# A four-layer transformer kernel on one core: MLP items moved among the slots, the PSUM banks assigned by another account, the rope cosines taken from SBUF

### What does this kernel compute?

```python
for layer in range(4):                     # heads: 16 of 8, 64, 64, 8 columns
    h = ln(x) * (1 + scale1) + shift1      # scale and shift: projections of a condition
    x = x + attention(q(h), k(h), v(h)) @ W_o + b_o      # layer 1: q and k with rope
    h = ln(x) * (1 + scale2) + shift2
    x = x + attention(q(h), k(ctx), v(ctx)) @ W_o2 + b_o2
    h = ln(x) * (1 + scale3) + shift3
    x = x + gelu(h @ W1 + b1) @ W2 + b2    # layer 2: (a * gelu(gate)) @ W2
```

### What does the change do?

The MLP items of layers 0 and 3 that fall in a narrow slot are no longer split: both up products run in one slot, four GELUs of 256 columns read PSUM with the bias, and the down product follows one slot later. The last layer's second MLP item moves from slots 125, 126 and 128 to 128 (up) and 131 (down), its third from 129 and 130 to 132 and 134; the fourth keeps 133 and 134. Slot 127 holds the last scores. In every slot the turn of the narrow heads back (`turn_back8`) stands ahead of the product of probabilities and values (`apply_probs8`). For the last pair and item VectorE, not ScalarE, copies the heads. The cosine product of rope reads the SBUF copy `unrotated` instead of PSUM, and the bank is free with that copy. The normalization subtracts the mean and multiplies in one pass, without the two small operations that made an offset. Bank places come from an account of TensorE, ScalarE and VectorE with other constants.

```diff
-def up_slot(i, half=0):
-    at = attention_out_slot(i - PAIRS) + (3 if GLU[layer_of(i)] else 2)
-    return at + half if in_halves(i) else at
...
-def in_halves(i):
-    at = attention_out_slot(i - PAIRS) + 2
-    return not GLU[layer_of(i)] and at in QUAD and is_narrow(QUAD[at][0])
...
+TAIL_UP = {ITEMS - 3: SLOTS, ITEMS - 2: SLOTS + 4, ITEMS - 1: SLOTS + 5}
+TAIL_DOWN = {ITEMS - 3: SLOTS + 3, ITEMS - 2: SLOTS + 6, ITEMS - 1: SLOTS + 6}
...
+def up_slot(i):
+    return TAIL_UP.get(i, attention_out_slot(i - PAIRS) + (3 if GLU[layer_of(i)] else 2))
...
 def down_slot(i):
-    return up_slot(i, 1) + (2 if in_halves(i) else 1)
+    return TAIL_DOWN.get(i, up_slot(i) + 1)
...
 def shared(n):
 
-    return n in NARROW_NO and not any(half == 1 or not in_halves(i) for i, half in ups_at(n - 1))
+    return n in NARROW_NO and not ups_at(n - 1)
...
-LENGTH = {"mod": 1.2, "heads": 1.0, "heads8": 0.55, "turned": 0.3, "back8": 0.25, "ctx": 0.3, "ctx_norm": 0.3, "ctx_proj": 0.45,
-          "norm": 0.25, "qk": 0.87, "qk8": 0.87, "back": 0.45, "o8": 0.25, "v": 0.43, "v8": 0.45, "out": 1.8, "up": 0.9}
-TAKEN = {"mod": 1.5, "heads": 1.0, "heads8": 0.8, "turned": 1.2, "back8": 0.8, "ctx": 0.6, "ctx_norm": 0.8, "ctx_proj": 0.8,
-         "norm": 1.0, "qk": 1.6, "qk8": 1.3, "back": 0.9, "o8": 1.5, "v": 0.9, "v8": 1.5, "out": 1.5, "up": 2.5}
-WIDE_SCORES, NARROW_SCORES, NARROW_SLOT = 1.0, 0.6, 3.3
+LENGTH = {"mod": 1.2, "heads": 1.0, "heads8": 0.95, "turned": 0.3, "back8": 0.25, "ctx": 0.3, "ctx_norm": 0.3, "ctx_proj": 0.45,
+          "norm": 0.25, "qk": 0.87, "qk8": 0.87, "back": 0.23, "o8": 0.25, "v": 0.43, "v8": 0.45, "out": 1.8, "up": 0.9}
+BY_SCALAR = {"turned": 0.6, "heads8": 0.4, "back8": 0.4, "ctx": 0.5, "ctx_norm": 0.5, "ctx_proj": 0.5, "norm": 0.8, "qk": 0.73,
+             "qk8": 1.0, "back": 0.35, "v": 0.73, "up": 0.9}
+BY_VECTOR = {"mod": 1.2, "heads": 0.95, "o8": 0.55, "v8": 0.45, "out": 1.2}
+WIDE_SCORES, NARROW_SCORES, TOP_AND_SHIFT, TABLES = 1.0, 0.7, 2.5, 1.3
 
 
...
     assert PLAIN_SLOTS == list(range(LENT_AT, BACK_AT + 1)) and BACK_AT + 1 in NARROW_NO
     never = 1e9
-    there, free, places, now = [None] * BANKS, [never] * RING_AT + [0.0] * (BANKS - RING_AT), {}, 0.0
+    there, free, places = [None] * BANKS, [never] * RING_AT + [0.0] * (BANKS - RING_AT), {}
+    pe, act, dve, probs = 0.0, 0.0, 0.0, {}
 
     def place(key, banks=1):
-        nonlocal now
+        nonlocal pe, act, dve
 
         at = min((range(r, r + banks) for r in range(BANKS + 1 - banks)), key=lambda some: max(free[r] for r in some))
         places[key] = (at, [there[r] for r in at])
-        now = max([now] + [free[r] for r in at]) + LENGTH[key[0]]
+        pe = max([pe] + [free[r] for r in at]) + LENGTH[key[0]]
+        if key[0] in BY_SCALAR:
+            done = act = max(act, pe) + BY_SCALAR[key[0]]
+        else:
+            done = dve = max(dve, pe) + BY_VECTOR[key[0]]
         for r in at:
-            there[r], free[r] = key, now + TAKEN[key[0]]
+            there[r], free[r] = key, done
...
     place(("mod", 0))
     for n in range(START, END):
-        began = now
         if n - 2 in WIDE_NO:
+            pe = max(pe, probs[n - 2])
             place(("heads", n - 2), 2)
         if n == BACK_AT + 1:
             places["scores", n] = (LENT, [there[r] for r in LENT])
+        shifted = dve
         if n in QUAD:
-            now += WIDE_SCORES if n in WIDE_NO else NARROW_SCORES
+            pe = max(pe, dve) + (WIDE_SCORES if n in WIDE_NO else NARROW_SCORES)
+            dve = max(dve, pe) + TOP_AND_SHIFT
         if n == LENT_AT:
             for r in LENT:
-                there[r], free[r] = ("scores", n - 1), now
+                there[r], free[r] = ("scores", n - 1), pe
         if n == BACK_AT:
             for r in LENT:
                 free[r] = never
         if n - 1 in QUAD:
+            pe = max(pe, shifted)
             place(("turned", n - 1, 0))
+            if n in SHARED_NO:
+                act += 0.6
             place(("turned", n - 1, 1))
+            probs[n - 1] = act
...
+        for i in back8_at(n):
+            place(("back8", i))
...
         if pair_end(n - 2):
+            pe = max(pe, probs[n - 2])
             place(("heads8", n - 2))
-        for i in back8_at(n):
-            place(("back8", i))
...
             place(("qk", m, 1))
+            if m in ROPE_NO:
+                dve += 1.4
...
-        for i, half in ups_at(n):
-            for u in range(F // 2 if i in GLU_MLP else 1):
-                place(("up", i, half, u))
-        if n in NARROW_NO:
-            now = max(now, began + NARROW_SLOT)
+        for i in ups_at(n):
+            if n in QUAD:
+                act += TABLES
+            for u in range(F if i in GLU_MLP else 2):
+                place(("up", i, u))
+            if n in QUAD:
+                act += TABLES
     return places
...
             if kind == "qk":
                 if i in ROPE_NO:
-                    return by_cos_ready, 2 * ROPE_NO[i] + key[2] + 1
+                    return unrotated_ready, 2 * ROPE_NO[i] + key[2] + 1
                 return qk_copied, 2 * PLAIN_NO[i] + key[2] + 1
...
                 pool.wait_ge(rstd_ready, k + 1)
-                nc.gpsimd.tensor_tensor(minus_rstd[p][:], rstd[p][:], minus_one[:], ALU.mult).then_inc(minus_ready, 1)
-                pool.wait_ge(minus_ready, k + 1)
-                nc.gpsimd.tensor_tensor(offset[p][:], mean_var[p][:, :, 0], minus_rstd[p][:],
-                                        ALU.mult).then_inc(offset_ready, 1)
-                pool.wait_ge(offset_ready, k + 1)
                 if i >= PAIRS:
 
                     pool.wait_ge(normT_ready, NORMT_NO[i - PAIRS] + 1)
                 for b in range(NB):
-                    last = nc.gpsimd.tensor_scalar(normed[p][:, b, :], xs[p][:, b, :], rstd[p][:, b:b + 1],
-                                                   offset[p][:, b:b + 1], ALU.mult, ALU.add)
+                    last = nc.gpsimd.tensor_scalar(normed[p][:, b, :], xs[p][:, b, :], mean_var[p][:, b, 0:1],
+                                                   rstd[p][:, b:b + 1], ALU.subtract, ALU.mult)
                 last.then_inc(normed_ready, 1)
...
-            def gelu(i, half):
+            def gelu(i):
                 e, layer = MLP_ITEM[i], layer_of(i)
-                for u in range(F // 2):
-                    f = F // 2 * half + u
-
-                    act.wait_ge(up_projected, F * e + (f + 1 if GLU[layer] else F // 2 * (half + 1)))
+                for f in range(F):
+                    u, half = (f, 0) if GLU[layer] else divmod(f, 2)
+
+                    act.wait_ge(up_projected, F * e + (f + 1 if GLU[layer] else 2 * (u + 1)))
                     if f == 0 and e >= 2:
 
                         act.wait_ge(out_projected, OUT_NO[MLP_ITEMS[e - 2]] + 1)
                     at = (layer * 2 + GLU[layer]) * F + f
                     bias = small_part("h_b")[:, at:at + 1]
                     if GLU[layer]:
-                        nc.scalar.activation(gate[e % 2][:, f, :], ring(("up", i, half, u))[:, W:2 * W], GELU[layer],
+                        nc.scalar.activation(gate[e % 2][:, f, :], ring(("up", i, u))[:, W:2 * W], GELU[layer],
                                              bias=bias).then_inc(gate_ready, 1)
                     else:
-                        nc.scalar.activation(hidden[e % 2][:, f, :], ring(("up", i, half, 0))[:, u * W:(u + 1) * W],
-                                             GELU[layer],
-                                             bias=bias).then_inc(hidden_ready, 1)
...
-            def take_up(i, half):
-
-                e, c, layer = MLP_ITEM[i], HALVES_MLP[i], layer_of(i)
-                act.wait_ge(up_projected, F * e + F // 2 * (half + 1))
-                if half == 0 and e >= 2:
-
-                    act.wait_ge(out_projected, OUT_NO[MLP_ITEMS[e - 2]] + 1)
-                for u in range(F // 2):
-                    f = F // 2 * half + u
-                    at = layer * 2 * F + f
-                    nc.scalar.activation(hidden[e % 2][:, f, :], ring(("up", i, half, 0))[:, u * W:(u + 1) * W], ACT.Identity,
-                                         bias=small_part("h_b")[:, at:at + 1]).then_inc(up_copied, 1)
-                if half == 1:
-                    act.wait_ge(up_copied, F * c + F)
-                    nc.scalar.activation(hidden[e % 2][:], hidden[e % 2][:], GELU[layer]).then_inc(hidden_ready, F)
+                        nc.scalar.activation(hidden[e % 2][:, f, :], ring(("up", i, u))[:, half * W:(half + 1) * W],
+                                             GELU[layer], bias=bias).then_inc(hidden_ready, 1)
...
                 for i in back8_at(n):
-                    take_back8(i)
+                    if i != LAST_ITEM:
+                        take_back8(i)
...
-                if pair_end(n - 2):
+                if pair_end(n - 2) and n - 2 != LAST:
                     copy_heads8(n - 2)
...
+            def copy_last_heads8():
```

(104 more changed lines are left out.)

### What does the profiler show before the change?

How to read it: one execution, slowest core, us unless ns; L and a number is a source line. 1 busy time by engine, 2 the same in 40 slices (tenths; PEclk the granted TensorE clock), 3 DMA queues, 4 the chain that set the end, 5 groups by cost and what they waited for, 6 DMA issues and landing times.

```text
span 809.5 us, 24195 instructions
## 1 busy us (share of the span) xinstructions
PE 723.9 (89%) x10088; PEld 595.2 (74%) x10088; DVE 481.2 (59%) x820; ACT 446.9 (55%) x948; POOL 342.5 (42%) x569
## 2 busy tenths in 40 slices
PE   5988878879999999999999999999999878887775
PEld 4766656658887877888888888888888767666554
DVE  4768855537667667666535545555554657886430
ACT  3657766554545355546566446445745546766561
POOL 5253533759788877778411200111020332423211
PEclk9989999989999999999999999999999999999897
DMA  9320000000000020000002000000000000000000
GB/s 331 135 106 2 2 2 2 2 2 2 2 2 3 2 87 21 2 2 2 2 2 106 2 2 2 2 2 2 2 4 1 2 2 2 3 3 2 9 7 13
DMA packets 5675, 17.72 MB, mean 22 GB/s; under 512 B 1472, under 2 KB 3776, under 8 KB 4800
## 3 DMA queue, kind: packets, MB, share of 16 engines
q1 hardware_dynamic: 5568, 16.18, 5.4%
HBM read 15.65 MB, written 0.52 MB: 20 GB/s over the span
## 4 chain that ended last, share of the span: by engine, by line
PE 76%; DVE 10%; ACT 6%; issue 5%; POOL 3%; DMA 0%; ACTq 0%; POOLq 0%; DVEq 0%
PE ps L1145 9%; PE ps L1326 9%; PE ps L1263 8%; PE ps L1264 7%; PE ps L1304 7%; PE ps L1174 6%; DVE top L957 5%; PE ps L1112 5%; PE ps L1199 5%; PE ps L1131 4%; PE ps L1121 4%; PE ps L1212 4%; DVE shifted L970 3%; PE ps L1288 2%; PE ps L1160 2%
## 5 line engine op out<-in xcount | busy, mean ns | idle before, releaser
L739 ACT ACTIVATE probsT<-ps 128x512 f32<-128x512 f32 x216 | 122.0, 596 | 251.2 <-PE ps L1174 247.0
L957 DVE TENSOR_REDUCE top<-ps 128x8 f32<-128x1024 f32 x128 | 156.4, 1222 | 47.9 <-PE ps L1112 36.7
L608 POOL TENSOR_TENSOR var_eps<-mean_var,epsilon 128x2 f32<-128x2 f32 x48 | 9.4, 195 | 346.5 <-DVE mean_var L913 346.5
L970 DVE TENSOR_TENSOR shifted<-ps,top 128x1024 f32<-128x1024 f32 (+1 forms) x128 | 141.2, 1103 | 4.4
L1038 DVE TENSOR_TENSOR xs<-ps,xs 128x256 f32<-128x256 f32 x48 | 20.3, 424 | 146.7 <-PE ps L1326 108.0
L666 POOL TENSOR_TENSOR qk<-unrotated,small_sb 128x512 f32<-128x512 f32 x64 | 80.5, 1277 | 43.7 <-ACT unrotated L835 43.7
L1174 PE MATMUL ps<-small_sb,shifted 64*128 64x64 f32 x2048 | 92.2, 231 | 0.1
L1174 PEld LDWEIGHTS ps<-small_sb,shifted 64*128 64x128 f32 x2048 | 77.8, 143 | 12.5 <-issue 2.0
L1145 PEld LDWEIGHTS ps<-v,probsT 128*64 128x64 f32 x2048 | 65.3, 137 | 28.4 <-issue 19.2
L1263 PE MATMUL ps<-hT,wide_w 128*128 128x256 f32 x256 | 82.2, 403 | 1.1 <-ACT probsT L739 1.0
L1145 PE MATMUL ps<-v,probsT 128*64 128x65 f32 x2048 | 73.8, 224 | 8.9 <-issue 5.9
(11 more groups left out here) (118 smaller groups left out, 1331.2 us busy)
## 6 DMA issues: line engine op xcount, KB each, us to landing
wide_w<-weights_dram SPq DMA_DIRECT2D x4, 2048.0 KB, 8.6
w_sb<-weights_dram SPq DMA_DIRECT2D x3, 512.0 KB, 11.8
wide_w<-mod_w_dram SPq DMA_DIRECT2D x1, 1408.0 KB, 10.8
small_sb<-small_dram SPq DMA_DIRECT2D x1, 1233.5 KB, 7.8
w_sb<-weights_dram SPq DMA_DIRECT2D x4, 256.0 KB, 11.8
w_sb<-weights_dram SPq DMA_DIRECT2D x1, 768.0 KB, 13.9
xs<-x_dram SPq DMA_DIRECT2D x4, 128.0 KB, 3.2
out_dram<-xs SPq DMA_DIRECT2D x4, 128.0 KB, 1.8
```

The costliest lines, as they stand in the source:

```text
L739: nc.scalar.activation(probsT[PROBS_AT[n]][:, :, HALF * half:HALF * half + HALF], ring(("turned", n, half)).rearrange("p (j n) -> p j n", ...
L957: nc.vector.tensor_reduce(top[k % 2][:].rearrange("p (h b) -> p h b", h=banks), score_blocks(n), AX.X, ALU.max, negate=True).then_inc(top_ ...
L970: nc.vector.tensor_tensor(shifted[k % 2][:, 0:some * each, :].rearrange("p (h b) m -> p h b m", b=each), score_blocks(n)[:, 0:some], top[k ...
```

### What were the times without the change?

| | |
|---|---|
| median of 3 runs | 811.32 us (806.13 to 813.27) |
| profiled execution: time, span | 811.59 us, 809.5 us |
| busy: TensorE, VectorE, ScalarE, GpSimd | 723.9, 481.2, 446.9, 342.5 us |
| TensorE busy, 0 to 190 us (first narrow slots and the start) | 152.3 us |
| TensorE busy, 190 to 400 us and 400 to 600 us | 203.6 us, 199.9 us |
| TensorE busy, 640 to 770 us and 770 to 810 us | 106.05 us, 24.6 us |
| chain that ended last: TensorE, VectorE, ScalarE, issue, GpSimd | 76%, 10%, 6%, 5%, 3% |

### What happened to the run time?

Faster: a run takes 4.4% less time than it did.

The changed kernel takes 773.6 us (median of 4 runs, 772.74 to 775.4); the kernel before, timed beside it, 808.79 us. The ratio is 0.9562 (95% interval 0.9507 to 0.9617), so the change saves about 35 us. The forecast was 790 us, between 779 and 803 us: the direction was right and the forecast gain was much too small.

A forecast was written before the change was run, and what follows sets the result against it. TensorE was taken to bound the rope and plain stages, a round of scores, row maximum and shift the narrow slots. Terms 5 + 8 + 6 + 3 + 1 - 2 = 21 us, off 811, gave 790 us, between 779 and 803 us.

The forecast's parts named there:

- the whole MLP items: Three MLP items besides the last layer's moved ones lose copies and the 1.06 us pass but crowd one slot: 3 us saved.
- the last products: At the end, the last down product, on a busier TensorE, may take about 2.0 us instead of 3.77, as may the up product.
- the move behind the last scores: Last layer's tail: second MLP item leaving its slots saves 8 us; third item's down product and faster last products save 6 us.
- the turn of the narrow heads: Narrow stages: turning back ahead of the product with the probabilities covers ScalarE's copy, 3.9 us in the last, 5 us with the first.
- the bank places: Anywhere in the kernel: new places may put small waits, so 2 us were taken back from the gain.
- The strongest way to a slower end: Rope: cosine products take turns with GpSimd's; their 43.0 us would use up its 43.7 us of waiting; 833 us if all on path.
- the shorter normalization: GpSimd's normalization, made shorter, was to save 1 us.

### Why the prediction had the direction right and the size wrong

The forecast was 21 us in parts; measured were 35 us. Point by point:

**Missed, and the largest single part: where the down product stands.** The forecast saw in the whole MLP items only fewer copies and a saved GELU pass, 3 us for three items. The sum put at nothing what counted: a whole item ends one slot after it starts, so its down product comes two slots earlier. In layer 0 that product feeds the normalization of the first rope items. Before, this normalization came when GpSimd was already busy with the rope products of the next slots, and TensorE waited for it. With only the two down products of layer 0 put back to slots 28 and 32 the kernel took 784.7 us instead of 773.6 us: 11.1 us, the main cause of the gain that was not forecast. TensorE then waits once for 6.3 us on the normalized tile, and slots 31 to 34 take 35.2 us instead of 25.6 us. The kernel before took 36.3 us there, with a wait of 3.7 us for that tile and one of 3.0 us for ScalarE; with the whole old arrangement of the MLP items the wait for the tile is 6.7 us. The copies and the pass themselves are worth nothing that can be seen: with the whole old arrangement the kernel took 791.9 us, 18.3 us more than the changed kernel, while the late down products (11.1 us) and the old tail (8.0 us) by themselves already make 19.1 us.

**Missed: what a stall costs after it has ended.** The terms were sums of waits. Behind the 6.3 us stall TensorE also ran at half clock (1.2 instead of 2.4 GHz): with the late down products two projections behind the wait take 0.85 us, in the changed kernel 0.43 us, and the granted clock from 150 to 172 us is 0.77 against 0.92. Over the whole execution the granted clock rose from 0.966 to 0.987. As an estimate from these two numbers and the spans, 0.034 x 809.5 - 0.013 x 773.3 = 17 us of full-speed time came back; it is an upper bound for what the clock saved, since TensorE was not busy in all of it, and it is not a further part but lies within the others. TensorE's busy time for as many instructions fell by 14.2 us. The forecast had counted the clock only for the last products, and there it held: an up product takes 1.97 us and two down products 3.58 us, where one of either had been forecast at about 2.0 us instead of 3.77.

**Right in place, too large: the move behind the last scores.** The forecast gave 8 us to the second item of the last layer and 6 us to the third, 14 us. With the old slots alone put back the kernel took 781.6 us: the move is worth 8.0 us. Two steps of the term fail. It added the GELU pass (1.06 us), the table load behind it (1.28 us) and a stall of TensorE of 3.0 us, but the stall is the wait for that pass and load. They ran from 774.8 to 777.2 us in the kernel before, and its chain goes on with the exponent behind them and the turn (L1183) that ends TensorE's wait of 3.0 us:

```profile
777.17 0.61 ACT probsT L739
...
777.82 0.45 PE ps L1183 x2
```

So 2.3 us were counted twice. And the forecast let the moved down product fill time in which TensorE waits, but it stands in the changed kernel's last chain with 3.24 us. That the traces save 13.9 us from slot 121 to the end, so close to the 14 us, is luck: with the old slots they lose 6.5 us of it, and the rest comes with other parts. The copies of the last heads on VectorE, the turn and the whole item in slot 121 are there too; no run tried the copies alone.

**Right in its waits, the size not resolved: the turn of the narrow heads.** Forecast 5 us; with the old order the kernel took 778.4 us, 4.8 us more, and the seven waits of 3.9 us were back. But its four executions took 773.5, 776.6, 780.2 and 785.0 us, at granted clocks of 0.998, 0.993, 0.982 and 0.978, so that the median meets the 5 us is partly luck.

**Wrong in sign in the rope slots, open in total: the bank places.** The forecast took 2 us off for them. With the old places the kernel took 775.7 us, 2.1 us more, a difference that the intervals leave open. The rope slots 36 to 64 show it clearly: 216.4 us before, 212.0 us after, 215.4 us with the old places, 218.3 us with the cosine product on PSUM. The gain there needs both the new places and the bank that is free earlier.

**Right on the danger, incomplete on the return: the cosine product.** The strongest way to a slower end was that the cosine products on VectorE and GpSimd's products over the same copy take turns. They do hold each other up: 1257 ns instead of 686, and 1638 instead of 1277; with the cosine product back on PSUM they take 687 and 1275. The Trainium skill's "SBUF — State Buffer" (Who interferes with whom) states that a VectorE instruction with two SBUF inputs contends with a GpSimd instruction that reads SBUF; these numbers agree. As forecast most of it fell into GpSimd's waiting, which shrank from 43.7 to 15.9 us (37.3 us with the product back on PSUM). What was not forecast is that the earlier free bank pays back the rest: with the product on PSUM the kernel took 773.8 us, the same as changed, with slots 25 to 36 shorter by 5.1 us (about 3 to 6 against the other runs) and slots 36 to 64 longer by 6.3 us.

**Wrong: the shorter normalization.** Two operations of 0.195 us went, but each of the two passes grew from 0.45 to about 0.80 us. With the old form the kernel took 771.8 us, and its ratio to the kernel before is the same 0.9562: no microsecond was saved.

Open: the parts put back one by one make 11.1 + 8.0 + 4.8 + 2.1 + 0.2 = 26.2 us of 35.2. The kernel with the old MLP arrangement still ends 15.9 us ahead of the kernel before, and only 7.1 us of that belongs to parts that were tried alone. The traces by stage say more. Slots 25 to 36 (10.4 us saved) go back to their old 85.6 us with the late down products alone. The rope slots (4.4 us) lose most or all of their gain by the old places alone (215.4 us) or by the cosine product on PSUM alone (218.3 us), so their two parts pay only together. Slots 95 to 121 (5.0 us) are back at 107.8 us with the turn alone. From slot 121 on (13.9 us) the old MLP arrangement loses 9.6 us and the turn 3.6 us, the latter in its slowest execution. These are single executions, and the 2.7 us up to slot 25 are not settled, nor is how the whole adds up in the times.

### What carries over to other kernels?

When work is moved, ask first what its result releases and on which in-order engine that stands in a queue: two slots earlier for a product of about 2 us saved 11 us here, because the small normalization behind it no longer queued behind larger work. Price a stall of TensorE with the half-clock stretch that follows it, from the rows of both levels, and not by the wait alone. When one part moves a cost from one stage to another (a longer instruction against an earlier free buffer), a single total can hide both, so compare the traces by stage.

### What did the hardware show that was not expected?

GpSimd's pass over 128x128 float32 with two per-partition scalars takes 447 to 452 ns as multiply and add, and 792 to 803 ns undisturbed as subtract and multiply; the same rise is seen on the context's 96 columns, 422 to 692 ns. Fewer instructions made the chain no shorter.

VectorE's cosine product between two SBUF inputs took between 679 and 1835 ns over its 64 instances, where the form with one input in PSUM took 678 to 693 ns.
